# One core, four state-space layers and cross-attention: the sums ahead of the chunks on TensorE, and one copy of u a step earlier on ScalarE

**Profiler page.** One profiled execution on the slowest core, in us unless ns is written; L12 is line 12 of the kernel. 1 busy time (PEld: TensorE's weight loads), 2 busy tenths in 40 slices (PEclk: granted clock), 3 DMA queues, 4 the chain that ended last, 5 costly groups with the idle time before them and its releaser, 6 DMA issues. The chain is left out here.

```text
span 2408.7 us, 22949 instructions
## 1 busy us (share of the span) xinstructions
PE 2148.2 (89%) x6128; PEld 1097.4 (46%) x6128; DVE 2155.7 (89%) x2329; ACT 1613.8 (67%) x2652; POOL 1898.2 (79%) x1202
## 2 busy tenths in 40 slices
PE   7698989898999999899989898989899997777988
PEld 5344535353545454444445353535354543333433
DVE  1799999999999999999999999999999999975552
ACT  4768595868686867777686859586868675433432
POOL 0589898999999898989898989899998989940000
PEclk9798999999999999999999999999999999888999
DMA  2443434544344444444434445443544444400000
GB/s 79 160 154 129 158 138 147 182 144 157 110 186 159 145 145 155 157 158 143 162 139 157 146 142 185 148 149 109 197 157 139 158 139 157 147 35 0 9 9 18
DMA packets 89026, 319.75 MB, mean 133 GB/s; under 512 B 14720, under 2 KB 19264, under 8 KB 88896
## 3 DMA queue, kind: packets, MB, share of 16 engines
q1 hardware_dynamic: 86256, 318.23, 37.6%
q10 hardware_dynamic: 2640, 0.06, 0.1%
HBM read 314.97 MB, written 3.28 MB: 132 GB/s over the span
## 5 line engine op out<-in xcount | busy, mean ns | idle before, releaser
L414 POOL TENSOR_TENSOR arena<-arena 128x1152 f32<-128x1152 f32 x512 | 1349.0, 2635 | 182.8 <-DVE arena L846 182.7
L846 DVE TENSOR_TENSOR_SCAN arena<-arena,ps 128x576 f32<-128x576 f32 x1024 | 1331.0, 1336 | 9.3 <-POOL arena L380 4.4
L506 PE MATMUL ps<-arena,ident 128*128 128x512 f32 x2048 | 1068.1, 636 | 117.6 <-POOL arena L414 109.0
L838 DVE TENSOR_TENSOR ps<-ps,arena 128x576 f32<-128x576 f32 x1024 | 719.7, 749 | 42.9 <-ACT ps L706 42.9
L506 PEld LDWEIGHTS ps<-arena,ident 128*128 128x128 f32 x2048 | 380.1, 197 | 508.6 <-issue 251.7
L698 ACT ACTIVATE arena<-dt,nega 128x575 f32<-128x575 f32 x512 | 379.6, 764 | 0.4
L698 ACT ACTIVATE arena<-arena,nega 128x575 f32<-128x575 f32 x512 | 377.4, 764 | 0.8 <-DVE arena L846 0.5
L496 PE MATMUL ps<-xn,w_in 128*128 128x288 f32 x1024 | 308.2, 428 | 21.5 <-ACT sz L602 14.0
L496 PEld LDWEIGHTS ps<-xn,w_in 128*128 128x128 f32 x1024 | 198.2, 198 | 193.3 <-issue 50.7
L464 PE MATMUL ps<-wexp,conv_diag 128*128 128x288 f32 x992 | 259.8, 405 | 0.0
L380 POOL TENSOR_TENSOR arena<-arena 128x128 f32<-128x128 f32 x512 | 236.5, 462 | 0.1
(11 more groups left out here) (160 smaller groups left out, 1862.3 us busy)
## 6 DMA issues: line engine op xcount, KB each, us to landing
arena<-bc_rows SPq DMA_DIRECT2D x512, 576.0 KB, 4.4
w_in<-in_w_dram SPq DMA_DIRECT2D x4, 1024.0 KB, 5.0
w_out<-out_w_dram SPq DMA_DIRECT2D x4, 512.0 KB, 4.1
arena<-w_dram SPq DMA_DIRECT2D x2, 1024.0 KB, 6.3
outT_dram<-arena SPq DMA_DIRECT2D x8, 256.0 KB, 2.0
h<-xT_dram SPq DMA_DIRECT2D x2, 768.0 KB, 8.8
bc_rows<-rstd SPq DMA_DIRECT2D x16, 72.0 KB, 1.6
h<-xT_dram SPq DMA_DIRECT2D x2, 256.0 KB, 4.9
```

Of the source, the lines that this page charges most:

```text
L414: nc.gpsimd.tensor_tensor(t[:], t[:], row, ALU.mult).then_inc(c_mul, 1)
L506: mm = nc.tensor.matmul(y_ps[:, lo:lo + MAIN], ident[:], st[s % SLOTS][:, e, 0:MAIN], start=n == 0, stop=n == NS - 1)
L838: nc.vector.tensor_tensor(dbu[:, at], u_ps[:, at], Bs[:, s % ROWS, :], ALU.mult).then_inc(dbu_ok, 1)
L846: nc.vector.tensor_tensor_scan(st[s % SLOTS][:, e, :], dA[s % SLOTS][:, e, :], dbu[:, T * e:T * e + T], 0.0, ALU.mult, ALU.add).then_inc(s ...
```

**Timings so far.**

| engine | busy us (share of the span) | instructions |
|---|---|---|
| TensorE, matmuls | 2148.2 (89%) | 6128 |
| VectorE | 2155.7 (89%) | 2329 |
| ScalarE | 1613.8 (67%) | 2652 |
| GpSimd | 1898.2 (79%) | 1202 |

**Reference program.**

```python
def mamba_block(x, ip_w, cw, cb, xp_w, dtp_w, dtp_b, A_log, Dp, op_w):   # x: 4 x 576 x 256
    xi, z = split(x @ ip_w.T)                        # 512 channels each
    xi = silu(conv4(xi, cw) + cb)
    dt, Bm, Cm = split(xi @ xp_w.T)                  # 16, 16, 16
    dt = softplus(dt @ dtp_w.T + dtp_b)
    h_t = exp(dt * A) * h_(t-1) + dt * Bm * xi       # 16 states per channel, 576 steps of time
    y = sum over the states of h_t * Cm, + xi * Dp
    return (y * silu(z)) @ op_w.T
for l in range(4):
    h = h + mamba_block(rmsnorm(h, norm_w[l]), ...)
x = rmsnorm(h, final_norm_w)[:, 64:]                 # then one cross-attention block with its MLP
```

**Patch.** On TensorE, in steps 1 to 31, the order of a chunk and the sum of a tile is exchanged: the sum of tile 0 of the step before, the first chunk, the sum of tile 1, the second chunk. Step 0 keeps its order (both sums, then the chunks). On ScalarE the copy of u for g = 1 moves from the head of step 15 (ahead of both decays that the step issues) into step 14, between the first decay and the first chunk taken there. The copy for g = 0 of the next unit stays at the head of step 31.

```diff
             for s in range(STEPS):
                 todo = chunks(i, s, ahead)
                 old = (i, p, s - 1) if s else (i - 1, 1 - p, STEPS - 1)
+                for e in range(GT):
+                    if s or not early(i, 1):
+                        state_sum(*old, e)
+                    if s and e < len(todo):
+                        chunk(i, p, todo[e], before)
+                        before = (i, todo[e])
                 if s == 0:
-                    for e in range(GT):
-                        if not early(i, 1):
-                            state_sum(*old, e)
                     for m in todo:
                         chunk(i, p, m, before)
                         before = (i, m)
-                else:
-                    for e in range(GT):
-                        if e < len(todo):
-                            chunk(i, p, todo[e], before)
-                            before = (i, todo[e])
-                        state_sum(*old, e)
                 if not ahead:
                     beside(s)
...
                 if s + LEAD == STEPS and ahead:
                     current_nega(i + 1)
-                if s == NS - 1:
-                    copy_u(i, 1)
-                elif s == STEPS - 1 and ahead:
+                if s == STEPS - 1 and ahead:
                     copy_u(i + 1, 0)
                 if go:
                     decay(*nxt, 0)
+                if s == NS - 2:
+                    copy_u(i, 1)
                 for m in todo[:1]:
                     take_chunk(i, p, m)
                 if go:
```

**Forecast.** The prediction took VectorE to bound the layers, waiting repeatedly only for ScalarE's copy of u. It summed 2407 - 30 (g = 1) + 54 (g = 0) to about 2430 us, 8 times in 10 between 2401 and 2450.

**Effect.** The kernel now needs 5.2% more time.

The changed kernel takes 2534.81 us (median of 4 runs, 2531.05 to 2535.55) against 2408.84 us (4 runs): a ratio of 1.0524, 95% interval 1.051 to 1.0538, or 126 us more. The forecast was 2430 us. Its profiled execution took 2535.55 us and has a span of 2533.5 us.

A forecast was written before the change was run, and what follows sets the result against it.

The forecast's parts named there:

- VectorE as the bound, with the copy of u as its one repeated wait: In the layers: VectorE bounds each step; its one repeated wait is for ScalarE's copy of u, 42.9 us in all.
- A new wait of 3.3 to 3.9 us in each of 15 units at g = 0, about 54 us: At g = 0: last z chunk must follow GpSimd's product and a half sum; copy ready at 1107.1 against 1103.31.
- About 30 us gained by the early copy at g = 1: At g = 1: copy no longer behind a chunk and a decay; 1.7 us a unit plus the last unit's longer wait.
- That the exchange does nothing else to VectorE: TensorE's new order does nothing for VectorE directly; tying chunks to GpSimd's product bites at g = 0, about 54 us.

**Why the prediction was wrong.**

The direction was right, 2430 us forecast and 2534.8 measured: +21 against +126. The forecast added up -30 us of waits at g = 1 and +54 at g = 0. What the traces show for VectorE is -10.1 us at g = 1, +90.5 at g = 0, +25.6 ahead of its scans, +8.6 ahead of its gates (the products of the summed states by silu(z)), 1.1 for DMA and 8.7 us of busy time: 124.4 of the 124.8 us of span. So two terms were mis-sized, and a third was missing.

**The main cause.** In the new order the last z chunk of a unit (step 30, the last piece of the next unit's projection z) runs behind a sum that has to wait for GpSimd's product of step 29. GpSimd is late there, because it has just made its extra product for the next unit. In ScalarE's program the copy of u, the decays, the Silu over z and the next unit's norm stand behind that chunk, and ScalarE stood idle until it came (5.5 us where the stall was longest). With this one chunk moved in the kernel before, and nothing else, the time is 2517.5 us against 2406.6 (+111). With the whole change but this one chunk at its old place it is 2447.1 us, 88 us less than with the whole change.

**VectorE as the bound, with the copy of u as its one repeated wait: right.** VectorE's waits and busy time account for the whole loss, as the sum above shows, and 80 us of it are waits for the copy (42.9 to 123.3).

**A new wait of 3.3 to 3.9 us in each of 15 units at g = 0, about 54 us: right in mechanism, too small.** It measured 4.8 to 7.0 us, 90.5 in all. Its terms:

| term | forecast | in the longest stall | mean of the 15 |
|---|---|---|---|
| end of GpSimd's product, against VectorE ready | 0.5 us ahead | 1.0 us behind | 0.9 us behind |
| sum of tile 0, then the z chunk | 2.0 us | 3.8 us | 2.9 us |
| emptying, decay, copy | 2.2 us | 2.2 us | 2.2 us |
| the wait | 3.7 us | 7.0 us | 6.0 us |

The larger miss is the first term, 1.4 us a unit: the forecast left GpSimd where it had been in the kernel before. Where only step 30 was changed, its product ended 0.6 us ahead of VectorE on average and the stalls were 5.0 us; with the whole new order but the copy for g = 1 in its old place it ended 0.6 us behind. So most of the lateness comes from the other late chunks. With the chunks of steps 20 to 23 (those that softplus waits for) back in their old order it ended only 0.2 us behind. They are part of the cause, and which chunks make the rest is open. The stalls didn't get shorter by it, 90.5 us again, since TensorE then took 3.6 us for the middle term.

That term is TensorE's clock: I took durations of a busy TensorE. In the longest stall it had stood idle for 2.63 us, and its granted clock in the stretch behind was 0.56, nearly at the lower of its two levels (1.2 and 2.4 GHz); in the busy stretch just behind that one it was 1.00. The sum took 1.9 us up to the start of the chunk, and not 0.95. In six units the clock stayed at 1.00 and the forecast's 2.0 us (2.1 measured) held. The Trainium skill ("TensorE: Matmul & The Clock Gate", section "What's actually happening") has the array's clock at one of these two levels, set by how busy the engine has recently been; the trace agrees, with nearly double times behind the wait. The trace of the kernel before had shown it as well: TensorE had the same wait of 2.62 us there, and the two sums behind it took 2.70 us at granted 0.71, where they take 1.88 to 1.98 on a busy TensorE.

**About 30 us gained by the early copy at g = 1: wrong, the waits there fell by 10.** The wait went from 2.3 to 2.6 us down to 2.1 in a unit, and the 5.6 us of the last unit went. I weighed that the chunks come later, but too lightly. The copy no longer stands behind the chunk of step 14, but still behind that of step 13. Before, ScalarE began to empty that one 3.7 us before VectorE was ready for the copied u (1034.90 against 1038.58), now 0.8 us (1092.68 against 1093.51).

Nor was the wait for the copy ever worth its 42.9 us. With the early copy alone it fell to 1.6 us and the time only by 3.2 us (2407.1 to 2403.9), because VectorE's gates then waited 43.5 us and not 9.7 for TensorE's sums. VectorE and TensorE are nearly level in steps 12 to 17: 3.8 and 3.7 us a step. In the new order the copy's place counted for more, but again not in full: without the early copy the waits at g = 1 were 49 us longer and the time 24 us (2558.7 against 2534.8). Taking the wait for the gain was a fault of its own.

**That the exchange does nothing else to VectorE: the missing term.** The forecast let the late chunk reach VectorE through the copy of u alone. It goes on behind that copy: Silu over z, squares, norm. GpSimd's wait for that norm rose from 33.9 to 75.9 us. GpSimd fell behind, and the scans waited 25.7 us for its tail sums (its sums over the last 64 times) where they had waited 4.4. In the other kernels the two move together: 43.4 and 4.6 us with the last z chunk at its old place, 80.2 and 28.9 with that chunk alone moved. No run held the norm back or forward by itself. With the copy for g = 0 put ahead of the late chunk the norm's wait was 116.3 us, the waits for the copy fell by 80 us and the time by 18 us only (2534.8 to 2516.9), as the scans waited 84.3 us and not 34.9. So what hurt was the chunk's lateness, and the copy was only the first thing to show it.

Open is how the 40 us that remain with the last z chunk at its old place divide over the other 39 chunks.

**What to carry to other kernels.**

If an engine's program is reordered, find the one place in the period where the engine that it will now wait for is furthest behind, and price that place: here it was one of 40 chunks and 111 us. Price the work behind a wait by rows that stand behind a wait, and not by those of a busy engine. Follow the late result through everything behind it in the next engine's program, not only to the first wait it causes; moving that first wait out of the way gave back 18 us. A wait that shows on the limiting engine may hide another engine's lateness: taking 41 us of it away gained 3. And a total that stays the same can hide two changes: with the softplus chunks back, GpSimd was less late and TensorE slower, and the stalls were 90.5 us both times.

**What the runs showed of the hardware.**

Behind an idle wait of 1.2 us TensorE was at its full clock in all six units that had one there (granted 1.00 over the sum and the chunk, 2.1 us). Behind one of 2.6 us it was well below in the other nine (granted 0.55 to 0.67, 3.1 to 3.8 us). With step 30 changed alone the wait was 3.6 us in all 15 units, and the granted clock behind it 0.50 to 0.73.

The length of one wait doesn't settle it. In the unit of the longest stall TensorE was at its full clock after one wait of 2.63 us (the sum at 1152.22 us took 1.12 us) and near its lower one after the next wait of 2.63 us (the sum at 1160.80 took 2.08 us, granted 0.56). In the six units with the short wait it was behind the earlier one, of 2.6 us, that the clock was below full (0.60 to 0.87 over 1.8 us). In the kernel before, the wait of 2.6 us in front of the sums of step 29 was followed by the full clock in six units and by less (0.50 to 0.92 over 1.7 us) in nine.

So the change didn't bring TensorE a new wait there; it put the z chunk behind one that it had. Against the 2.1 us at full clock, the lower clock added 1.7 us in each of the three longest stalls and 0.7 us on average, all of it on the path.
